# One edge tile in 32 fetched row by row from two other queues, and a rewritten opening stage, in a graph network kernel

## The chip, the cores and the metric

The kernel runs on one core of one Trainium2 chip. The metric is the device time of one execution in microseconds (us), lower is better. Three executions of the kernel before took 3380.55, 3380.83 and 3381.59 us.

## What is computed

A graph has 6250 nodes with 96 features and 206250 directed edges, sorted by destination, each with 32 edge features.

```python
neigh1 = mean_agg(x)          # mean of x[src] over the edges into each dst
neigh2 = mean_agg(neigh1)
x = layernorm(x + 0.5*neigh1 + 0.5*neigh2)
edge_input = concat([x[src], edge_attr])                      # 206250 x 128
messages = gelu(edge_input @ mW1 + mb1) @ mW2 + mb2
gates = sigmoid(gelu(edge_input @ gW1 + gb1) @ gW2 + gb2)
aggregated = segment_sum(messages * gates, dst)
update = gelu(concat([x, aggregated]) @ uW1 + ub1) @ uW2 + ub2
x = layernorm(layernorm(x + update) * ln_g + ln_b)
```

## The kernel before, in words

The edges lie in tiles of 128. Each engine has one instruction stream written out by hand; semaphores join them. The stages in order of time:

**Opening** (lines 1083 to 1205 on VectorE). It casts `dst` and `src`, finds for every group of three tiles (`QT`) the least destination, by a reduction, transposes (lines 671, 677) and spreading matmuls (lines 684, 690), and from it the keys `low`, `high`, `key` and `place_key` by which edges are counted. Its last step zeroes `acc` (line 1204) and raises `s_meta`, for which TensorE, SyncE and GpSimd wait. Meanwhile ScalarE (lines 982, 986) and GpSimd (lines 569, 574) split `x` into three bf16 parts, and GpSimd doubles `x_nm` (line 586).

**First pass** (`count_chunk`). 56 chunks of 24 tiles become count matrices: VectorE writes one-hot tiles `ol` (line 1274) and `okey` (line 1280), TensorE multiplies them (line 713), ScalarE moves the counts out of PSUM to four slabs in `room` (line 1002), TensorE multiplies slab and split `x` (line 720), SyncE stores the slabs. A smaller part of the edges is gathered by GpSimd from a table (line 596).

**Second pass** (`spread_chunk`). SyncE loads the stored slabs (`reload`, line 506), TensorE multiplies them with `neigh1`.

**Node phase.** The first normalisation, and a product per node that is stored as `hidden_table`, 6272 rows of 192 float32 (768 bytes).

**Third pass** (lines 895 to 934 on TensorE, 1036 to 1059 on ScalarE, 1576 to 1620 on VectorE, 629 to 640 on GpSimd, 519 to 525 on SyncE). 202 groups of 8 tiles run through a ring of four buffers (`RING`), so that 50 turns of four groups and two more make the pass. For each tile GpSimd gathers 128 rows of `hidden_table` with one indirect DMA (line 636), 1612 in all. In its order of one iteration VectorE adds the edge part to group g+2 (`add_node_part`, line 1581, two halves), takes the gate products of g+1 (lines 1588 to 1594), adds the window sum of g to `acc` (line 1540) and then raises `row_free`, and weighs g+1 (lines 1599, 1602). ScalarE takes the gelu of g+2 in two halves (line 1040) and the tanh of g+1 (line 1045). GpSimd's gather of group g+4 waits for `row_free` of group g. SyncE waits for the gather of g and refills `idx` (line 467) and, after the edge product, `ea_sb` (line 471).

```python
for t in range(tiles_of(g)):
    pool.indirect_dma_start(hid[:, k, t, 0:D2], None, hidden_table,
        bass.IndirectOffsetOnAxis(ap=idx[:, k, t:t + 1].bitcast(U32), axis=0),
    ).then_inc(pass3.gathered[k], 16)
```

**Last phase.** The update layers and both normalisations, by 7 chunks of nodes.

Of the kernel before, what the change touches and what calls it, by code (L numbers as in the profile page):

```python
# [5 lines left out]
ALU = mybir.AluOpType  # L6
# [5 lines left out]
U32 = mybir.dt.uint32  # L12
AX_X = mybir.AxisListType.X

P = 128
# [35 lines left out]
KWS = [-(-(b - a) * NT // 4) * 4 for a, b in SPANS]  # L51
# [14 lines left out]
FAR = 8192.0  # L66
XS = D + 2

assert NC * C == NT and (NG * GE - E) < GE and NW * W <= AW and N + WIN <= AW and NQ * QT <= NTILE
# [4 lines left out]
def bass_gnn(nc, x, src, dst, ea, w_node, w_edge, w_msg2, w_gate2, b_gate2, w_upd1x, w_upd1a, b_upd1,  # L74
# [4 lines left out]
    x3_tables = [nc.dram_tensor(f"x3_table{p}", [NP, 3 * XS], BF16, kind="Internal").ap() for p in range(2)]  # L79
    counts = nc.dram_tensor("counts", [NCC, P, NT * CW], F16, kind="Internal").ap()  # L80
# [4 lines left out]
    with ExitStack() as ctx:  # L85
# [71 lines left out]
        dst_i = within(0, NTILE, I32)  # L157
        src_i = within(NTILE, NTILE, I32)
        src_rows_i = within(2 * NTILE, 2 * GE, I32)[0:NG // 2, :].rearrange("g (h e) -> g h e", h=2)
        src_rows_f = within(2 * NTILE + 2 * GE, 2 * GE)[0:NG // 2, :].rearrange("g (h e) -> g h e", h=2)  # L160
        at0 = 2 * NTILE + 4 * GE
        neg_least = within(at0, NQ)
        least_red = within(at0 + NQ, 5)
        least_diag = within(at0 + NQ + 5, 5 * P).rearrange("p (q n) -> p q n", q=5)
        at1 = at0 + NQ + 5 + 5 * P
        base = within(at1, NQP)
        base_far = within(at1 + NQP, NQP)
        rel = within(at1 + 2 * NQP, NQP)
        wide = within(at1 + 3 * NQP, NQP)
        good = within(at1 + 4 * NQP, NTP)  # L170
        good_q = within(at1 + 4 * NQP + NTP, NQ)
        chunk_base = within(at1 + 5 * NQP + NTP, NCH)
        at2 = at1 + 5 * NQP + NTP + NCH
        any_wide = within(at2, 1)
        step_f = within(at2 + 1, CP)
        step_in = within(at2 + 1 + CP, CP)
        step_at = within(at2 + 1 + 2 * CP, CP)
        step_sum = within(at2 + 1 + 3 * CP, 1)
        iota_i = within(at2 + 2 + 3 * CP, 2 * KB, I32)
        step_i = within(at2 + 2 + 3 * CP + 2 * KB, CP, I32)  # L180
        picked = within(at2 + 2 + 4 * CP + 2 * KB, NQP)[0:CW, :].rearrange("p (c i) -> p c i", i=CP)
        low_i = within(2 * NTILE, NTILE, I32)
        src_less = within(2 * NTILE + 2 * GE, NTILE)
        assert at2 + 2 + 4 * CP + 2 * KB + NQP <= ROOM
# [13 lines left out]

        idx = sb("idx", [P, RING, GT], I32)
        ea_sb = sb("ea_sb", [P, RING, 2 * P])  # L200
        ext = sb("ext", [P, 2, NG])
# [6 lines left out]
        wide_slab = sb("wide_slab", [P, NT, QW], F16)  # L208
        gate_dot = sb("gate_dot", [P, GT])
# [39 lines left out]
        hot01_ps = psum[:, 6, 0:GT * W].rearrange("p (t w) -> p t w", t=GT)  # L249
        turned = slots[:, 0:C, :]  # L250
# [8 lines left out]
        s_pro = sem("s_pro")  # L259
        s_src_set = sem("s_src_set")  # L260
        s_src_turned = sem("s_src_turned")
        s_least = sem("s_least")
        s_least_turned = sem("s_least_turned")
        s_least_diag = sem("s_least_diag")
        s_least_spread = sem("s_least_spread")
        s_good = sem("s_good")
        s_good_summed = sem("s_good_summed")
# [33 lines left out]
        class CountPass:  # L301

            def __init__(self, name):
# [11 lines left out]
                self.w_added = sem(f"{name}_w_added")  # L315
                self.done = sem(f"{name}_done")

        count1, count2 = CountPass("c1"), CountPass("c2")

        class Gathered:  # L320

# [98 lines left out]
        def gathered_by(g, i):  # L420

            return 16 * (GT * i + tiles_of(g))
# [1290 lines left out]
```

## Time and profile before

| | us |
|---|---|
| median of three executions | 3380.83 |
| the profiled execution, own time | 3386.97 |
| its span, first to last instruction | 3385.2 |
| opening, to the first one-hot tile | 0 to 70.2 |
| first pass | 70.2 to about 772 |
| second pass | about 796 to 1200 |
| third pass, first gather to last | 1261.8 to 3283.7 |

Engines are PE (TensorE), PEld (its weight loads), DVE (VectorE), ACT (ScalarE), POOL (GpSimd) and SP (SyncE); SPq and POOLq are their DMA queues. In the timelines a row has start, duration, engine, line, operation, output <- input and, in brackets, the idle time before it and who ended it; "x6" is six instructions of that kind in a row.

### The profile page before, as it was taken

To read this page: it belongs to the slowest core of one execution; us is meant where nothing else is said; L and a number is where in the kernel's file an instruction comes from. 1 tells how busy PE (TensorE), PEld (TensorE's weight loads), DVE (VectorE), ACT (ScalarE), POOL (GpSimd) and SP (SyncE) were. 2 spreads that over 40 slices of the span, in tenths; PEclk is the share of its full clock that TensorE was granted. 3 is DMA by queue.
4 is the path that set the end of the run, shared out by engine and by line. 5 is a ranking of instruction groups with operands and counts; after the bars stand their busy time and mean duration, and the time that the engine had idled before them with its cause. 6 is when DMAs were issued, how large, how long until landed. Compare 5 with 4: busy or idle time off the path is not lost. (4 is left out here: it accounts for less than half of the span.)

```text
span 3385.2 us, 53315 instructions
## 1 busy us (share of the span) xinstructions
PE 2489.2 (74%) x15506; PEld 2109.9 (62%) x15507; DVE 2089.7 (62%) x4642; ACT 826.2 (24%) x1126; POOL 2275.0 (67%) x2262
## 2 busy tenths in 40 slices
PE   2999999998999966666666666666666666666655
PEld 1777777776777755565655656565656556565653
DVE  8999999995333364555555555555555555555557
ACT  2555555551000021211212121211212121211211
POOL 4665565504777627777777777777777777777765
PEclk6999999999999977777777676767777777767677
DMA  4644444416877713333333333333333333333321
GB/s 95 202 158 166 168 164 156 167 77 213 283 270 274 248 61 92 92 92 91 93 91 93 91 93 92 92 92 91 93 91 93 91 93 91 93 92 91 93 71 29
DMA packets 206842, 416.29 MB, mean 123 GB/s; under 512 B 76543, under 2 KB 158016, under 8 KB 193482
## 3 DMA queue, kind: packets, MB, share of 16 engines
q0 software_dynamic: 105024, 201.96, 23.2%
q1 hardware_dynamic: 101770, 213.75, 18.0%
q8 instruction: 23, 0.38, 0.0%
q14 instruction: 25, 0.20, 0.0%
HBM read 317.44 MB, written 98.09 MB: 123 GB/s over the span
## 5 line engine op out<-in xcount | busy, mean ns | idle before, releaser
L636 POOL DMA_INDIRECT room<-hidden_table,idx x1612 | 1530.7, 950 | 504.8 <-issue 491.2
L921 PE MATMUL psum<-w_edge_sb,ea_sb 128*128 128x192 f32 x3232 | 997.0, 495 | 527.7 <-DVE room L1581 526.1
L921 PEld LDWEIGHTS psum<-w_edge_sb,ea_sb 128*128 128x128 f32 x3232 | 921.4, 308 | 556.0 <-DVE room L1581 539.1
L1581 DVE TENSOR_TENSOR room<-room,psum 128x768 f32<-128x768 f32 x404 | 367.3, 951 | 662.8 <-DMA room<-hidden_table,idx 652.0
L720 PE MATMUL psum<-x,room 128*128 128x291 bf16 (+1 forms) x5488 | 763.4, 287 | 6.0 <-DVE x L1371 6.0
L596 POOL DMA_INDIRECT room<-x_table,row_index x480 | 532.3, 1109 | 306.5 <-issue 179.3
L1040 ACT ACTIVATE room<-room 128x768 f32<-128x768 f32 x404 | 340.6, 843 | 1406.2 <-DVE room L1581 1402.0
L720 PEld LDWEIGHTS psum<-x,room 128*128 128x128 f16 x5488 | 534.2, 97 | 163.9 <-DVE x L1371 7.3
L902 PE MATMUL psum<-room 128*97 128x64 f32 x3224 | 318.2, 252 | 201.5 <-DVE room L1602 201.5
L902 PEld LDWEIGHTS psum<-room 128*97 128x97 f32 x3224 | 295.2, 167 | 271.8 <-issue 212.3
L1002 ACT CAST room<-psum 128x784 f16<-128x784 f32 x448 | 361.9, 812 | 357.5 <-PE psum L713 357.1
L1280 DVE TENSOR_SCALAR okey<-iota_key,key_now 128x392 f16<-128x392 f16 (+2 forms) x1344 | 377.7, 343 | 5.2 <-PE psum L713 5.2
L713 PE MATMUL psum<-okey,ol 128*128 128x392 f16 (+2 forms) x2240 | 340.0, 282 | 40.9 <-DVE okey L1280 39.9
L713 PEld LDWEIGHTS psum<-okey,ol 128*128 128x128 f16 x2240 | 198.9, 97 | 113.9 <-issue 39.8
L1274 DVE TENSOR_TENSOR ol<-iota_lo,low_now 128x768 f16<-128x768 f16 x224 | 212.8, 950 | 4.2 <-PE psum L713 4.1
L1592 DVE TENSOR_REDUCE gate_dot<-psum 128x8 f32<-128x768 f32 x202 | 193.4, 957 | 7.0
L1588 DVE TENSOR_TENSOR psum<-room,psum 128x768 f32<-128x768 f32 x202 | 193.0, 955 | 0.1
L1540 DVE TENSOR_TENSOR acc<-acc,psum 97x64 f32 x202 | 44.8, 222 | 193.5 <-issue 191.0
L1528 DVE TENSOR_TENSOR psum<-psum,local 128x512 f32<-128x512 f32 x202 | 141.3, 700 | 28.9
L1602 DVE TENSOR_TENSOR room<-psum,gate 128x512 f32<-128x512 f32 x202 | 139.7, 691 | 21.0
L1248 DVE COPY summed<-psum 128x97 f32<-128x97 f32 (+1 forms) x112 | 28.5, 254 | 190.5 <-PE psum L720 182.3
L596 POOL DMA_INDIRECT t<-x_table,row_index x96 | 105.7, 1101 | 29.3 <-issue 29.3
(188 smaller groups left out, 1164.9 us busy)
## 6 DMA issues: line engine op xcount, KB each, us to landing
counts<-room SPq DMA_DIRECT2D x52, 1568.0 KB, 5.4
room<-counts SPq DMA_DIRECT2D x52, 1568.0 KB
ea_sb<-in_ea SPq DMA_DIRECT2D x202, 128.0 KB
room<-hidden_table,idx POOLq DMA_INDIRECT x1612
room<-x_table,row_index POOLq DMA_INDIRECT x480
hidden_table<-room SPq DMA_DIRECT2D x7, 672.0 KB, 3.5
x_table<-x SPq DMA_DIRECT2D x1, 3601.5 KB, 23.7
x_table<-x SPq DMA_DIRECT2D x7, 514.5 KB, 6.2
```

The source lines that it names most:

```text
L596: pool.indirect_dma_start(row_of(t), None, x3_tables[p], bass.IndirectOffsetOnAxis(ap=row_index[:, at:at + 1].bitcast(U32), axis=0),).then ...
L636: pool.indirect_dma_start(hid[:, k, t, 0:D2], None, hidden_table, bass.IndirectOffsetOnAxis(ap=idx[:, k, t:t + 1].bitcast(U32), axis=0),). ...
L713: mm = nc.tensor.matmul(psum[:, first + b, (a - b * BL) * NT:(e - b * BL) * NT], ol_t, okey_t[:, (a - lo) * NT:(e - lo) * NT], start=(t == ...
L720: mm = nc.tensor.matmul(psum[0:CW, bank, 0:3 * width], slab[:, t * CW:(t + 1) * CW], x3[:, t, :, 0:width], start=(t == 0), stop=(t == NT - 1))
L902: mm = nc.tensor.matmul(win_ps, rhs_rows(k, t), hot[:, t, :], start=(t == 0), stop=(t == tiles_of(g) - 1))
L921: mm = nc.tensor.matmul(pre_ps[h][:, t, :], ea_sb[:, k, h * P:h * P + P], w_edge_sb[:, t, :], start=True, stop=True)
L1002: nc.scalar.copy(slab[:, :, q * QW:(q + 1) * QW].rearrange("p h (b l) -> p h b l", b=2), counted(2 * (q % 2))).then_inc(evacuated, 1)
L1040: nc.scalar.activation(part, part, ACT.Gelu).then_inc(hidden_done, 1)
L1274: nc.vector.tensor_tensor(ol[:, T // OLT, :, :], iota_lo[:, :].unsqueeze(1).to_broadcast([P, OLT, P]), low_now[:, k % 2, T:T + OLT].unsque ...
L1280: nc.vector.tensor_scalar(okey[:, T % HOTS, 0:n_], iota_key[:, 0:n_], key_now[:, k % 2, T:T + 1], None, ALU.is_equal).then_inc(hot_set, 1)
L1581: nc.vector.tensor_tensor(part, part, pre_ps[h], ALU.add).then_inc(pre_added, 1)
L1592: nc.vector.tensor_reduce(gate_dot[:, :], prod_ps, AX_X, ALU.add).then_inc(gate_dotted, 1)
```

## The change

Two parts, in one diff.

**Third pass.** Of every turn of four groups, tile 0 of group 3 is no longer gathered by GpSimd. Its 128 rows come by 128 DMAs of one row each (768 bytes), into a tile of its own, `row_tile`. SyncE issues 72, 18 after each of its four refills; ScalarE issues 56, 14 after each of its four tanhs. The byte address of each row is read from a list in SBUF to a register, six (SyncE) or seven (ScalarE) registers with one load. The lists come by one small DMA per turn from `row_bytes`, which the second pass computes. VectorE waits for all 128, adds the row tile's edge part in an instruction of its own, and raises `row_tile_read`, for which both queues wait ahead of the next turn's rows. In the diff `row_by_row(k)` is 1 for k = 3 and otherwise 0; the first `fetch_rows` is SyncE's, and the last hunk is ScalarE's `group`, behind gelu(g + 2) and tanh(g + 1).

```diff
+SPR, SPB = 18, 6
+ACR, ACB = 14, 7
+ROWB = 2 * D * 4
-                for t in range(tiles_of(g)):
+                for t in range(row_by_row(k), tiles_of(g)):
...
             def add_node_part(g, k, i):
+                    t0_ = row_by_row(k) if h == 0 else 0
+                    if t0_:
+                        for q in range(RING):
+                            dve.wait_ge(row_in[q], 16 * (SPR + ACR) * (i + 1))
+                        nc.vector.tensor_tensor(hid[:, k, 0, 0:D2], row_tile, pre_ps[h][:, 0, :], ALU.add)\
+                            .then_inc(row_tile_read, 1)
+                        dve.wait_ge(row_tile_read, i + 1)
+                    part = hid[:, k, HALF * h + t0_:HALF * h + HALF, 0:D2]
...
+            def fetch_rows(q):
+                sp.nop(nofuse=True)
+                for first_row in range(q * SPR, (q + 1) * SPR, SPB):
+                    row_at = [sp.alloc_register(f"sp_row{next(row_names)}") for n in range(SPB)]
+                    sp.load(row_at, row_list_sp[:, first_row:first_row + SPB])
+                    for n in range(SPB):
+                        at = sp.snap(row_at[n], donate=True, min_val=0, max_val=(NP - 1) * ROWB)
+                        p = first_row + n
+                        sp.dma_start(row_tile[p:p + 1, :].bitcast(U8), hidden_bytes[:, bass.ds(at, ROWB)])\
+                            .then_inc(row_in[q], 16)
             def refill3(g, k, i):
...
+                if k == RING - 1:
+                    sp.wait_ge(row_tile_read, i + 1)
+                    sp.wait_ge(row_listed_sp, 16 * (i + 2))
+                fetch_rows((k + 1) % RING)
+                if k == RING - 2 and not isinstance(i, int):
+                    list_rows(i + 1)
...
...
             def group(g, k, i):
+                if k == 0:
+                    if not isinstance(i, int) or i < TURNS:
+                        fetch_rows(RING - 1)
+                    if not isinstance(i, int):
+                        list_rows(i + 1)
+                elif not isinstance(i, int):
+                    if k == 1:
+                        act.wait_ge(row_tile_read, i + 1)
+                        act.wait_ge(row_listed_act, 16 * (i + 2))
+                    fetch_rows(k - 1)
```

Ahead of the first turn ScalarE issues 42 rows before its first gelu, and SyncE 18. In the second pass VectorE gets two small instructions at chunk 1 (a cast and a multiplication by 768), SyncE stores `row_bytes` at `reload` of chunk 3, and the first four `ea_sb` loads move there from the opening, behind a wait for those two instructions.

**Opening.** The least and the greatest destination of every tile are now found on transposed tiles in PSUM; whether a group is too wide is decided on 15 columns, not on 1614. `src` is cast and turned back by ScalarE, which also zeroes `acc` in two halves. What remains on VectorE ahead of `s_meta` in full width:

```diff
-            step(nc.vector.memset(acc[:, :], 0.0))
+            nc.vector.tensor_scalar(dst_scaled[:, 0:NQ * QT], dst_f[:, 0:NQ * QT], float(NT), None, ALU.mult)
+            full = (NB - 1) * QT
+            for turned_, a, b in ((2, 0, 8), (3, 8, full)):
+                dve.wait_ge(s_dst_turned, turned_)
+                nc.vector.tensor_reduce(tile_min[:, a:b], dst_turned[:, a:b, :], AX_X, ALU.min)
...
+            nc.vector.tensor_reduce(tile_max[:, 0:full], dst_turned[:, 0:full, :], AX_X, ALU.max).then_inc(s_diag, 1)
...
+            dve.wait_ge(s_src_kept, 6)
+            step(nc.vector.tensor_scalar(scaled, src_f[:, 0:NQ * QT], P / 2 + 0.5, 1.0 / P, ALU.add, ALU.mult))
+            step(nc.vector.tensor_scalar(high_f, scaled, WHOLE, -WHOLE, ALU.add, ALU.add))
+            nc.vector.tensor_copy(high[:, 0:NQ * QT], high_f)
+            nc.vector.scalar_tensor_tensor(out=low[:, 0:NQ * QT], in0=high_f, scalar=-float(P), in1=src_f[:, 0:NQ * QT],
+                                           op0=ALU.mult, op1=ALU.add)
+            step(nc.vector.tensor_tensor(key[:, counted_tiles], high_f[:, counted_tiles], dst_scaled[:, counted_tiles],
+                                         ALU.add))
+            step(nc.vector.tensor_tensor(key_by[:, gq:, :], key_by[:, gq:, :],
+                                         base_spread[:, gq:].unsqueeze(2).to_broadcast([P, NQ - gq, QT]), ALU.add))
             dve.sem_inc(s_meta, 1)
...
+                        if isinstance(c, int) and c == 0:
+                            find_places()
+                        if isinstance(c, int) and c == 1:
+                            find_wide()
```

`find_places` (14 instructions, the widest 544 elements: `chunk_base`, `place_key`, `chunk_i`) and `find_wide` (9 instructions: the gathered tiles' keys, `n_group_i`, `any_i`) are run by VectorE inside the first pass, in the middle of chunks 0 and 1.

## Rows read from the trace of the kernel before

**Rows 1.** The page, part 1: busy time, share of the span, instructions of each engine.

```profile
PE 2489.2 (74%) x15506; PEld 2109.9 (62%) x15507; DVE 2089.7 (62%) x4642; ACT 826.2 (24%) x1126; POOL 2275.0 (67%) x2262
```

**Rows 2.** Busy time by stretch: opening, first, second and third pass.

```profile
0.00:60.00 60.00, 8.87 (x35) 6.94 (x36) 51.03 (x63) 11.22 (x15) 39.16 (x29) 0.66 0.36 90
...
300.00:420.00 120.00, 115.16 (x926) 85.78 (x924) 114.21 (x351) 61.95 (x77) 70.98 (x55) 1.00 0.47 162
...
2000.00:2600.00 600.00, 391.10 (x1917) 361.46 (x1915) 324.73 (x480) 117.81 (x180) 453.96 (x480) 0.73 0.35 92
```

**Rows 3.** The costliest group of the page.

```profile
L636 POOL DMA_INDIRECT room<-hidden_table,idx x1612 | 1530.7, 950 | 504.8 <-issue 491.2
```

**Rows 4.** Timeline of the third pass, one group, cut to what the sums use.

```profile
2201.59 0.30 ACT L1045 ACTIVATE gate_tanh<-gate_dot,half_b_gate 128x8 f32<-128x8 f32 x1 [1.02 <-DVE gate_dot L1592]
...
2206.39 0.95 POOL L636 DMA_INDIRECT room<-hidden_table,idx  x1 [0.30 <-issue]
2207.64 0.95 POOL L636 DMA_INDIRECT room<-hidden_table,idx  x1 [0.30 <-issue]
2207.91 1.82 DVE L1581 TENSOR_TENSOR room<-room,psum 128x768 f32<-128x768 f32 x2 [3.28 <-DMA room<-hidden_table,idx]
2207.94 0.33 SPq L467 DMA_DIRECT2D idx<-in_src  x1
2208.55 0.33 SPq L471 DMA_DIRECT2D ea_sb<-in_ea  x1
...
2211.63 0.30 ACT L1045 ACTIVATE gate_tanh<-gate_dot,half_b_gate 128x8 f32<-128x8 f32 x1 [1.02 <-DVE gate_dot L1592]
2211.74 0.70 DVE L1528 TENSOR_TENSOR psum<-psum,local 128x512 f32<-128x512 f32 x1
...
2213.37 0.22 DVE L1540 TENSOR_TENSOR acc<-acc,psum 97x64 f32 x1 [0.92 <-issue]
```

**Rows 5.** Timeline, start of the third pass: first and eighth gather, first addition.

```profile
1261.81 3.25 POOL L636 DMA_INDIRECT room<-hidden_table,idx  x1 [13.59 <-DMA hidden_table<-room]
...
1272.88 0.95 POOL L636 DMA_INDIRECT room<-hidden_table,idx  x1 [0.30 <-issue]
...
1275.61 1.82 DVE L1581 TENSOR_TENSOR room<-room,psum 128x768 f32<-128x768 f32 x2 [10.88 <-issue]
```

**Rows 6.** DMA issues of the page: KB each, median us from issue to landing.

```profile
idx<-in_src SPq DMA_DIRECT2D x202, 4.0 KB, 1.6
```

**Rows 7.** Timeline of SyncE's queue in the opening.

```profile
17.09 0.28 SPq L477 DMA_DIRECT2D w_msg_sb<-in_w_msg  x1
...
27.21 0.43 SPq L467 DMA_DIRECT2D idx<-in_src  x1
27.68 0.43 SPq L471 DMA_DIRECT2D ea_sb<-in_ea  x1
```

**Rows 8.** Timeline of VectorE in the opening.

```profile
5.51 1.00 DVE L1111 CAST local<-room 128x1616 f32<-128x1616 int32 x1 [1.42 <-DMA room<-in_dst]
...
10.40 0.68 DVE L1119 TENSOR_REDUCE room<-psum 128x4 f32<-128x512 f32 x1
...
16.58 1.84 DVE L1138 TENSOR_TENSOR key<-local,room 128x1614 f32<-128x1614 f32 x1
...
25.99 2.95 DVE L1148 SCALAR_TENSOR_TENSOR room<-local,room 128x1614 f32<-128x1614 f32 x1
...
31.84 1.33 DVE L1155 TENSOR_TENSOR room<-room 128x8 f32<-128x8 f32 x1
...
57.00 2.83 DVE L1192 TENSOR_TENSOR key<-local,room 128x1614 f32<-128x1614 f32 x1
...
70.24 0.96 DVE L1274 TENSOR_TENSOR ol<-iota_lo,low_now 128x768 f16<-128x768 f16 x1
```

**Rows 9.** Timeline of GpSimd in the opening: first and last piece of its work on `x`.

```profile
19.74 3.45 POOL L569 TENSOR_TENSOR t<-x_nm,x 128x672 f32<-128x672 f32 x2 [17.41 <-ACT x L982]
...
45.09 13.04 POOL L586 TENSOR_TENSOR x_nm<-x_nm 128x672 f32<-128x672 f32 x7
```

More of the change, by code:

```diff
@@ L177, in bass_gnn, with before @@
[L177 to L184, printed above, removed]
+        room_at = [0]
+        def before(n, dt=F32):
+            room_at[0] += n
+            return within(room_at[0] - n, n, dt)
@@ new lines, in bass_gnn @@
+        dst_i = before(NTILE, I32)
+        dst_scaled = before(NTILE)
+        src_rows_i = before(2 * GE, I32)[0:NG // 2, :].rearrange("g (h e) -> g h e", h=2)
+        src_rows_wide = before(2 * GE)
+        src_rows_f = src_rows_wide[0:NG // 2, :].rearrange("g (h e) -> g h e", h=2)
+        src_f = before(NTILE)
+        assert room_at[0] <= (SLABS - 1) * NT * CW // 2
+        room_at[0] = (SLABS - 1) * NT * CW // 2
+        dst_last = [before(GLAST * QT) for way in range(2)]
+        tile_min = before(NB * QT)
@@ L187, in bass_gnn @@
+        group_rel = before(NQ)
+        any_wide = before(1)
+        batch_far = before(GTURNS * CP)
+        step_f = before(CP)
+        step_in = before(CP)
+        step_at = before(CP)
+        step_sum = before(1)
+        step_i = before(CP, I32)
+        iota_i = src_f[:, 0:2 * KB].bitcast(I32)
+        assert room_at[0] <= SLABS * NT * CW // 2
         HW = D2 + 1
@@ L353, in bass_gnn @@
         pass3 = EdgePass("p3")
+        row_src = sem("row_src")
+        row_scaled = sem("row_scaled")
+        row_kept = sem("row_kept")
+        row_listed_sp = sem("row_listed_sp")
+        row_listed_act = sem("row_listed_act")
+        row_in = [sem(f"row_in{q}") for q in range(RING)]
+        row_tile_read = sem("row_tile_read")
         ea_loaded = [sem(f"ea_loaded{k}") for k in range(RING)]
@@ L761, in wide_pairs @@
                         with pe.If(m > 1), pe.Fori(1, m):
-                            before = pe.snap(more, min_val=0, max_val=NQ * NQW)
-                            pe.wait_ge(ps.w_hot, before + 1)
-                            pe.wait_ge(ps.w_added, before + 1)
+                            before = pe.snap(more, min_val=0, max_val=2 * NQ * NQW)
+                            pe.wait_ge(wide.hot, before + 1)
+                            pe.wait_ge(wide.added, before + 1)
                             for t in range(QT):
@@ new lines, in _ @@
+            step(nc.vector.tensor_reduce(tile_min[0:GLAST, full:], dst_turned[0:GLAST, full:, :], AX_X, ALU.min))
+            step(nc.vector.tensor_reduce(group_base, tile_min.rearrange("p (q t) -> p q t", t=QT), AX_X, ALU.min))
+            for q in range(NB):
+                n_ = min(P, NQ - q * P)
+                last = nc.vector.tensor_scalar(group_diag[0:n_, q, 0:n_], ident[0:n_, 0:n_], group_base[0:n_, q:q + 1],
+                                               -float(NT), ALU.mult, ALU.mult)
@@ L1209, in _ @@
             column = dve.alloc_register("dve_column")
+            dve.reg_mov(more, 0)
+            dve.reg_mov(wides, 0)
             def copy_keys(c, parity):
```

447 lines of the change are left out of this document (274 added, 173 removed).

## The prediction

> **What bounds the kernel.** I began with the busy shares: no engine has more than 74% of the span [rows 1], so the bound changes from stage to stage and the table by stretch must be read [rows 2]. In the opening VectorE alone is busy, 51 of 60 us, while TensorE has 9. In the first pass TensorE has 115 of 120 us and VectorE 114; TensorE, at its full clock there, is bound, and VectorE is just behind. In the third pass nobody seems full: TensorE 391 of 600, VectorE 325, ScalarE 118, GpSimd 454. But GpSimd's gathers have 0.30 us of issue between them and nothing else [rows 3]: 950 ns busy, started every 1.25 us [rows 4]. Eight make 10.03 us, and VectorE's additions come 10 us apart and wait 3.3 us for the gathered rows. GpSimd's queue therefore sets the pace of the longest stage, 2022 of 3385 us.
>
> **Third pass, what is removed.** One gather in 32, for 50 turns. The start spacing in steady state is 1.254 us, so a turn falls from 32 x 1.254 = 40.1 to 31 x 1.254 = 38.9 us, and 50 turns give 62.7 us, if nothing else takes longer than 38.9 us per turn.
>
> **SyncE's queue.** Per turn it issues 72 rows, 8 refills, one list and 12 register loads. No row-sized DMA from a register is in the trace. Nearest are refills of the third pass: 0.33 us each, and 0.61 us from start to start with a wait and address arithmetic between [rows 4]. Back to back in the opening they are 0.43 us, started every 0.47; a weight load with 97 rows took 0.28 [rows 7]. So one row costs between 0.32 (0.28 and the 0.04 gap) and 0.61 us. I take 0.37, the refill of the same stage with the bare gap, since its form (address from a register) is the nearest and the row needs no multiplication. A register load has no row either; VectorE's gap of 0.92 us before line 1540 holds two [rows 4], so 0.4 to 0.45 us each, 0 to 0.9 as bounds. A turn: 72 x 0.37 = 26.6, refills 4 x (0.61 + 0.33 + 0.1) = 4.2, loads 12 x 0.42 = 5.0, list and branch 0.6: 36.4 us. That is 2.4 us under 38.9. Solved for the row, the queue keeps pace up to 0.40 us and gives back the entire gain of the pass at 0.42. This is a thin margin, and it is where the prediction may fail.
>
> **When the last quarter lands.** SyncE's fourth quarter for group G (the one with the row tile) starts when group G-1 has been gathered. Until G is gathered are 7 gathers, 8.8 us. It needs refills 1.0, 18 x 0.37 = 6.7, loads 1.3, landing 1.6 [rows 6]: 10.6 us, so 1.8 us late. This lateness is paid by slack. A group's last gather lands 1.8 us after the instruction's end (1272.88 + 0.95 to 1275.61 [rows 5]), so the next group's issue begins 1.5 us before the addition and the one after it at +8.6 us; it needs the `row_free` that comes 5.7 us after an addition (2207.91 to 2213.59 [rows 4]). The spare is 2.8 us, and VectorE's own idle time is 3.3. So 1.8 us of lateness costs nothing.
>
> **ScalarE's queue.** 56 rows, 8 loads, a list: 20.7 + 3.4 + 0.4, with 12 activations whose execution adds 8.0: 32 us, under 38.9. Its fourth quarter stands behind the tanh of two groups earlier, which ends 4.0 us after the addition of G-1 (2207.91 to 2211.93 [rows 4]). In strict order it lands at 4.0 + 14 x 0.37 + 0.8 + 1.6 = 11.6 us, 2.8 us late: exactly the spare. Strict order is the upper bound; an issue that needn't wait for the tanh is the lower and costs nothing. I take zero. The Trainium skill (Advanced Engine Details and Errata, Sequencer Loop and Engine Queue Depths) says that a compute instruction is pushed to a queue, 8 deep on ScalarE, waits there, and later instructions are read meanwhile; by it the rows leave well before the tanh runs and this term is 0. No row of this trace shows it.
>
> **VectorE in the pass.** One more addition of a quarter of the width (0.3 us) and its write, five waits: +0.6 us per turn, inside 3.3 us of idle time; if that cover went, 30 us. DMA traffic: the rows carry the bytes that the gather carried.
>
> **Start of the pass.** ScalarE's 42 first rows take about 42 x 0.37 + 2.5 = 18 us from 1261, when it waits for its first gelu until 1276 anyway; 3 us late, inside the ring's lead of four groups: 0, at most 5.
>
> **Opening.** VectorE's steps ahead of `s_meta`, from rows of like size [rows 8]: constants 2.1 to 6.1 us; cast of `dst` 1.0; `dst_scaled` and three short ones 1.5; reductions from PSUM at 0.68 per 512 elements, 3456 elements (1536 twice and 384), 4.6; about 1.9 of waiting for TensorE's 18 transposes; diagonals 1.0, columns 1.1: near 17.2. Spreading matmuls as now, 2.5, diagonals 1.0: near 20.5. Then six wide ones: three at 1.0, 2.95, 1.5, 1.9: 9.4. ScalarE's two clears (6 us), cast and copies of `src` end near 18 and lie beside. So `s_meta` falls near 30 us, 31 with waits, and the first one-hot tile at 31 instead of 70.2: 39 us earlier. Three things are given back. `find_places` and `find_wide` stand in VectorE's order in chunks 0 and 1, where it has no spare: 4.9 + 4.2 = 9.1 us bare, 16 as upper bound; I take 12.5. And GpSimd's 21 instructions on `x` (19.7 to 58.1 us [rows 9]) now run beside chunks 0 to 2. Beside them VectorE's instructions stretch: 8 elements took 1.33 us, and one shape 2.83 instead of 1.84 [rows 8]. Over the opening I count about 12 us of stretch; three quarters, 9 us, move into the first pass. TensorE, bound from chunk 2 on, absorbs 2. Opening: 39 - 12.5 - 9 + 2 = 19 us gained; bounds 8 and 31.
>
> **Second pass.** SyncE's wait at `reload` of chunk 3 holds the slab loads about 6 us, beside the two short casts of VectorE; four slabs are in hand, so 1 us, bounds 0 and 7.
>
> **Sum.** -62.7 - 19 + 1 = -81 us. Against the profiled execution's 3387 us that is 3306; its time is 6 us over the median, so against the median of 3380.8 it is 3300.
>
> **Rivals.**
> 1. The row tile comes later than the spare covers (either queue a little dearer, strict order on ScalarE, or landing over 1.6 us). With a row at 0.41 to 0.45 on ScalarE in strict order each turn grows 0.5 to 1.2 us: the pass gains 38 to 0, total 3325 to 3365. For: both sums of lateness end near the spare. Against: 3 us more of VectorE idle. Chance 0.16.
> 2. Slower: SyncE's issue becomes the bound. Its price is the row: at 0.47 (the opening's spacing [rows 7]) a turn is 72 x 0.47 + 9.8 = 43.6 us, 3.5 over now, +175 us for the pass, 3537 in total. It decides from 0.42 us for the pass and from 0.43 for the kernel, as the opening pays some. For: that spacing is in the trace. Against: the same DMAs took 0.33 in this pass. Chance 0.14.
> 3. Both queues share one descriptor generator. 137 issues a turn at 0.33 make 45.2 us: +255 us, 3617. No row shows two such queues at once. Chance 0.06. The Trainium skill (Perfetto Trace Analysis, DMA Instruction, HWDGE) describes such a block as shared by two sequencers and locked for each DMA; by that rule the change loses, and nothing in the trace tests it.
> 4. The opening gives nothing, since counting is held by the split of `x` or by stretch: 3318. For: GpSimd's split ends at 45. Against: it is needed from chunk 1. Chance 0.06.
>
> **How the numbers follow.** The forecast has 0.58, with 3283 to 3312 as its own range, from the opening's bounds. A measurement of this kernel can tell about 0.2%, 6.8 us, from no change. Faster: 0.58 + 0.06 + 0.12 of rival 1 = 0.76. Same: 0.04 of rival 1 and 0.01 of rival 2 = 0.05. Slower: 0.13 + 0.06 = 0.19. The range goes from 3283 to 3420; beyond are rival 3 and most of rival 2, 0.17, and 0.02 below.
>
> **What would show it.** Right: gathers 1.25 us apart with no gap at the group's edge, additions of four groups 38.9 us apart, 1562 gathers, row issues of SyncE 0.37 us apart, the first `ol` near 31 us, chunks 0 and 1 longer by 5 to 8 us. Wrong: gathers waiting for VectorE once a turn (rival 1 or 2; it is 2 if SyncE's queue has no gap), issues stretched where both queues are active (3), VectorE waiting in chunk 0 or 1 (4).

## The result, and the profile after

The changed kernel took 3681.0 us (median of 4 runs, 3678.6 to 3684.9) where the kernel before took 3381.2: a ratio of 1.0887, 95% interval [1.0870, 1.0904]. It is 300 us slower; the forecast was 81 faster. Three stages moved. The first one-hot tile stands at 30.8 us (before: 70.2). The third pass nevertheless starts late, with its first gather at 1298.2 against 1261.8. From there to the last gather it takes 2276.4 us against 2021.0. So two losses have to be found. The third pass starts 36.4 us later, where the forecast had it 18 earlier: some 55 us, and as VectorE's loop of the first pass shows below, they are lost there. The third pass itself is 255 us longer.

The page of the profile after, the lines that answer to [rows 1], [rows 3] and [rows 6], with two groups of VectorE and the queue that brings in instructions:

```profile
PE 2452.1 (67%) x15525; PEld 2071.2 (56%) x15526; DVE 2083.2 (57%) x4707; ACT 810.5 (22%) x1135; POOL 2208.9 (60%) x2212
...
q14 instruction: 85, 0.70, 0.1%
...
L739 POOL DMA_INDIRECT room<-hidden_table,idx x1562 | 1477.8, 946 | 814.2 <-issue 814.2
...
L1801 DVE TENSOR_TENSOR room<-key,psum 128x192 f32<-128x192 f32 x50 | 17.7, 355 | 508.3 <-DMA key<-hidden_table 508.3
...
L1478 DVE TENSOR_TENSOR ol<-iota_lo,low_now 128x768 f16<-128x768 f16 x224 | 215.6, 963 | 44.4 <-issue 44.1
...
key<-hidden_table SPq DMA_DIRECT2D x3600, 0.8 KB
key<-hidden_table ACTq DMA_DIRECT2D x2800, 0.8 KB
```

There are 50 gathers fewer, as meant, but GpSimd's idle time ahead of them rose from 505 us [rows 3] to 814. VectorE waits 508 us, some 10 in each turn, for the row tile. No engine's busy time grew: each is busy for a smaller share than before, which says that the bound is something that does not count as busy.

**Third pass.** The timeline of VectorE in the kernel after, the additions of the row tile; then that of GpSimd, its one gather in that turn with more than 0.4 us ahead of it:

```profile
2207.24 0.35 DVE L1801 TENSOR_TENSOR room<-key,psum 128x192 f32<-128x192 f32 x1 [10.45 <-DMA key<-hidden_table]
...
2252.12 0.35 DVE L1801 TENSOR_TENSOR room<-key,psum 128x192 f32<-128x192 f32 x1 [9.87 <-DMA key<-hidden_table]
```

```profile
2213.90 0.94 POOL L739 DMA_INDIRECT room<-hidden_table,idx  x1 [7.02 <-issue]
```

A turn takes 45 us, not 38.9, and GpSimd stands for 7 us of it. The timeline of SyncE's queue in the same turn (a row with x18 is 18 DMAs and what stands between them), and the single forms of its two lines between 2000 and 2600 us (least, median and greatest duration in ns):

```profile
2206.97 0.36 SPq L533 DMA_DIRECT2D ea_sb<-in_ea  x1
2208.74 8.44 SPq L605 DMA_DIRECT2D key<-hidden_table  x18
2217.85 0.36 SPq L529 DMA_DIRECT2D idx<-in_src  x1
2218.49 0.36 SPq L533 DMA_DIRECT2D ea_sb<-in_ea  x1
2220.51 1.92 SPq L605 DMA_DIRECT2D key<-hidden_table  x6
```

```profile
L601 SPq TENSOR_LOAD <-key x160: 877/1244/1551, 1999.1 to 2599.2; - x160
```

```profile
L605 SPq MOVE key<-hidden_table x954: 29/29/38, 2000.7 to 2598.9; - x191
L605 SPq DMA_DIRECT2D key<-hidden_table x954: 227/228/307, 2000.7 to 2599.0; - x191
```

SyncE's queue has no idle time: from the refill to the rows stand 1.4 and 1.7 us, and that is a register load and the instructions around it. Of a turn of 45 us it has 0.4 us in gaps of more than 0.15. A row costs 0.23 us, started every 0.32, less than the 0.37 of the forecast. A load of six registers costs 0.88 to 1.55, mean 1.23, where the forecast had 0.42. Twelve a turn are 14.7 us in place of 5.0.

**First pass.** VectorE's timeline at the end of one turn of its loop, in the kernel after:

```profile
147.29 0.27 DVE L1442 TENSOR_TENSOR acc<-acc,psum 97x112 f32 x1 [0.57 <-issue]
151.54 0.96 DVE L1478 TENSOR_TENSOR ol<-iota_lo,low_now 128x768 f16<-128x768 f16 x1 [3.98 <-issue]
```

The gap stands at the loop's back branch, in every turn, and waits for no engine. It is the 44.1 us of "issue" on the page's L1478. Queue q14 carries the instructions: 85 packets of 8 KB, where the page of before has 25. Nearly all of the new ones fall into the first pass, five a turn. Up to the last back branch, 11 turns take 54.9 us each on the mean, 50.1 before.

### The profile page after: what moved, and what is told of

It is laid out like the page before. It is cut to its first block and busy times, and to the rows that moved or that the text cites. A ratio compares the mean times of both kernels' runs of the same rounds, so it can differ in the third digit from the quotient of the medians.

```text
span 3676.8 us, 67967 instructions
## 1 busy us (share of the span) xinstructions
PE 2452.1 (67%) x15525; PEld 2071.2 (56%) x15526; DVE 2083.2 (57%) x4707; ACT 810.5 (22%) x1135; POOL 2208.9 (60%) x2212
## 5 line engine op out<-in xcount | busy, mean ns | idle before, releaser
L739 POOL DMA_INDIRECT room<-hidden_table,idx x1562 | 1477.8, 946 | 814.2 <-issue 814.2
L1042 PE MATMUL psum<-w_edge_sb,ea_sb 128*128 128x192 f32 x3232 | 899.7, 457 | 731.2 <-DVE room L1805 727.1
L1042 PEld LDWEIGHTS psum<-w_edge_sb,ea_sb 128*128 128x128 f32 x3232 | 830.6, 281 | 754.8 <-DVE room L1805 736.1
L1181 ACT ACTIVATE room<-room 128x768 f32<-128x768 f32 x404 | 324.2, 837 | 1821.5 <-DVE room L1805 1440.4
L1023 PE MATMUL psum<-room 128*97 128x64 f32 x3224 | 361.1, 272 | 314.9 <-DVE room L1826 314.9
L1805 DVE TENSOR_TENSOR room<-room,psum 128x768 f32<-128x768 f32 (+1 forms) x404 | 357.0, 925 | 357.8 <-DMA room<-hidden_table,idx 345.1
L1023 PEld LDWEIGHTS psum<-room 128*97 128x97 f32 x3224 | 335.8, 186 | 381.9 <-issue 325.6
L1485 DVE TENSOR_SCALAR okey<-iota_key,key_now 128x392 f16<-128x392 f16 (+2 forms) x1344 | 390.6, 353 | 8.2 <-PE psum L833 7.4
L833 PE MATMUL psum<-okey,ol 128*128 128x392 f16 (+2 forms) x2240 | 350.8, 287 | 61.9 <-DVE okey L1485 61.2
L1801 DVE TENSOR_TENSOR room<-key,psum 128x192 f32<-128x192 f32 x50 | 17.7, 355 | 508.3 <-DMA key<-hidden_table 508.3
L1478 DVE TENSOR_TENSOR ol<-iota_lo,low_now 128x768 f16<-128x768 f16 x224 | 215.6, 963 | 44.4 <-issue 44.1
```

Of the source, the lines that this page charges most:

```text
L833: mm = nc.tensor.matmul(psum[:, first + b, (a - b * BL) * NT:(e - b * BL) * NT], ol_t, okey_t[:, odd + (a - lo) * NT:odd + (e - lo) * NT], ...
L1023: mm = nc.tensor.matmul(win_ps, rhs_rows(k, t), hot[:, t, :], start=(t == 0), stop=(t == tiles_of(g) - 1))
L1042: mm = nc.tensor.matmul(pre_ps[h][:, t, :], ea_sb[:, k, h * P:h * P + P], w_edge_sb[:, t, :], start=True, stop=True)
L1181: nc.scalar.activation(part, part, ACT.Gelu).then_inc(hidden_done, 1)
L1478: nc.vector.tensor_tensor(ol[:, T // OLT, :, :], iota_lo[:, :].unsqueeze(1).to_broadcast([P, OLT, P]), low_now[:, k % 2, T:T + OLT].unsque ...
L1485: nc.vector.tensor_scalar(okey[:, T % HOTS, 0:n_], iota_key[:, from_:from_ + n_], key_now[:, k % 2, T:T + 1], None, ALU.is_equal).then_inc ...
```

## Experiments

"Turn" is the third pass's period for four groups: the last gather's start less the first's, less 14 us for the last groups, over 50. Kernels with fixed addresses leave out which rows are fetched.

| run | what differs | us | ratio to before [95%] | turn, us |
|---|---|---|---|---|
| before | | 3381 to 3386 | | 40.1 |
| after | | 3681.0 | 1.0887 [1.0870, 1.0904] | 45.2 |
| e1 | after, no rows | 3421.3 | 1.0115 [1.0098, 1.0132] | 40.1 |
| e2 | after, loop moved back | 3621.0 | 1.0705 [1.0688, 1.0723] | 45.2 |
| e3 | after, fixed addresses | 3388.9 | 1.0020 [1.0011, 1.0030] | 39.4 |
| e4 | before, loop pushed | 3436.8 | 1.0160 [1.0143, 1.0177] | 40.1 |
| e5 | e2, no rows | 3361.2 | 0.9939 [0.9922, 0.9956] | 40.0 |
| e6 | e2, 18 and 14 registers a load | 3503.3 | 1.0360 [1.0343, 1.0378] | 42.8 |
| e7 | e2, 2 registers a load | 4285.2 | 1.2670 [1.2648, 1.2691] | 58.5 |
| e8 | e6, ScalarE's last quarter earlier | 3432.6 | 1.0149 [1.0132, 1.0166] | 41.4 |
| e9 | e2, fixed, ScalarE earlier | 3308.1 | 0.9771 [0.9755, 0.9787] | 38.9 |
| e10 | e8, 17 and 15 rows | 3490.5 | 1.0309 [1.0292, 1.0326] | 42.6 |
| e11 | e8, 16 and 16 rows | 3313.3 | 0.9787 [0.9771, 0.9804] | 39.0 |
| e12 | e2, SyncE's addresses fixed | 3459.8 | 1.0215 [1.0198, 1.0232] | 42.0 |
| e13 | e11, lists 8 bytes on | 3523.3 | 1.0411 [1.0395, 1.0427] | 43.2 |
| e14 | e8, 20 and 12 rows | 3332.9 | 0.9846 [0.9832, 0.9859] | 39.4 |
| e15 | e11, 4 registers a load | 3450.5 | 1.0199 [1.0184, 1.0215] | 41.8 |
| e16 | after, 16 and 16, one load | 3466.6 | 1.0243 [1.0228, 1.0259] | 40.9 |
| e17 | e11, ScalarE as in after | 3408.7 | 1.0079 [1.0062, 1.0095] | 41.1 |

### The parts of the change alone

**e1, the opening alone.** No tile is fetched row by row:

```
-            return 1 if k == RING - 1 else 0
+            return 0
```

(and the calls of `fetch_rows` and `list_rows` go.)

> The changed kernel with its new opening, and the third pass as it was: all 32 tiles of a turn are gathered by GpSimd, and no row is fetched by registers. Theory: the change loses in two places that have nothing to do with each other. In the first pass VectorE's loop stops for 3.5 us at its back branch in each of 11 turns (some 44 us), which eats the opening's gain: the third pass of the changed kernel starts 36.4 us late (1298.2 against 1261.8). The third pass itself then takes what it took before, so this kernel stands at about 3381 + 36 = 3417 (3408 to 3427). Rival, my prediction's own reading: the opening is worth 19 us wherever the rows are not fetched, and what is late in the first pass comes from the rows' set-up: 3362. Second rival: the delay of the first pass costs nothing at the end, 3381.

Measured 3421.3: the theory. The third pass is as before; the new opening alone makes the kernel 39 us slower.

**e2, the loop moved back.**

```
-            for free in (*pass3.row_free, pass3.window_added, pass3.more_added):
-                dve.sem_inc(free, 1)
+            for free in (*pass3.row_free, pass3.window_added, pass3.more_added):
+                pool.sem_inc(free, 1)
...
```

> The changed kernel with the 25 semaphore increments of its opening taken from VectorE's stream and issued by GpSimd, so that VectorE's first-pass loop stands 25 instructions earlier in its program (at or ahead of where the kernel before has it; the change had pushed it 17 later). Nothing else is different. Theory: the stop at the loop's back branch is a fetch of instructions that the loop's new place brings, and goes away: the 64 instruction DMAs of the first pass fall back to about 10, the turn of four chunks from 54.4 to 50.2 us, and the time from 3681 to about 3637 (3625 to 3645). Rival: the stop comes from the opening's new order (GpSimd's gathers start 24 us earlier and stand beside VectorE otherwise); the loop's place is nothing to it, and the time stays within 8 us of 3681.

The page of this run, and VectorE's timeline at the same place of the loop:

```profile
q14 instruction: 30, 0.25, 0.0%
...
L1478 DVE TENSOR_TENSOR ol<-iota_lo,low_now 128x768 f16<-128x768 f16 x224 | 215.9, 964 | 4.2 <-PE psum L848 4.1
```

```profile
148.24 0.27 DVE L1442 TENSOR_TENSOR acc<-acc,psum 97x112 f32 x1 [0.57 <-issue]
148.95 0.96 DVE L1478 TENSOR_TENSOR ol<-iota_lo,low_now 128x768 f16<-128x768 f16 x1 [0.44 <-PE psum L848]
```

The stop is gone, and 60 us with it, more than the 44 expected. The gap is 3.9 to 4.1 us in place of 0.4, but a turn grows by 5.1 (49.8 to 54.9). The branch is taken back 11 times, which makes 56 us; the other 4 of the 60 are not found, and in the two traces the third pass differs by as much (2276.4 and 2272.4 us). That TensorE and ScalarE drain behind VectorE and have to be filled again is my reading of the 1.5 us by which a turn grows more than its gap; no run separates it.

**e4, the same from the other side.** Twenty increments of an unused semaphore stand ahead of the loop of the kernel before:

```
+            for _n in range(20):
+                dve.sem_inc(s_unused, 1)
```

> The kernel before with 20 increments of a semaphore that nobody waits for put ahead of VectorE's first-pass loop, which so stands 20 instructions later (the change had pushed it 17). Theory: the place of the loop alone brings the stop: some 44 instruction DMAs more in the first pass, the turn of four chunks from 50.2 to 54.3 us, 11 turns x 4.1 = 45, and the time goes from 3381 to about 3426 (3415 to 3432). Rival: the place is nothing; 20 increments of some 0.05 us are 1 us, 3382.

Measured 3436.8, 11 more than expected, again from the turns (55.1 us each, 50.1 before). VectorE's timeline there and the page:

```profile
162.42 0.27 DVE L1241 TENSOR_TENSOR acc<-acc,psum 97x112 f32 x1 [0.72 <-issue]
166.19 0.96 DVE L1277 TENSOR_TENSOR ol<-iota_lo,low_now 128x768 f16<-128x768 f16 x1 [3.49 <-issue]
```

```profile
q14 instruction: 80, 0.66, 0.1%
```

Counting VectorE's records in the traces (one for each instruction that the trace has), the loop's first back branch is record 558 before, 575 after, 550 in e2 and 578 in e4, and the loop's body has 321. The stop is there at 575 and 578 and not at 550 and 558. So it is the place of the code and nothing that it does. The Trainium skill (Runtime: NRT & Kernel Launch, Instruction fetch mechanics) says that instructions come in blocks of 256, that two blocks are held at a time on engines other than TensorE, and that a taken branch whose target is not held must fetch it first. The four runs agree with it: by that rule a loop of 321 has room in two blocks at some places and needs three at others, and five packets more come in each turn where the stop is. A record's number is not its address, so which block holds what is not shown. The exact edge, which lies between 558 and 575, was not looked for.

**e5, the opening alone without that stop.**

> The new opening alone, with VectorE's first-pass loop back in its old place (the 25 increments are GpSimd's), and no rows fetched by registers. Theory: the two losses are apart, so what the move gave with the rows (3681.0 to 3621.0, 60 us) it gives without them: 3421.3 - 60.0 = 3361 (3354 to 3368), 0.6% under the kernel before; the means of the first pass then start 18 us ahead of before, as my prediction had it. Rival: the 60 us were only there because the rows' set-up stands in the first pass; without it the stop at the back branch costs 11 x 4.1 = 45 and the time is 3376.

Measured 3361.2, 20 us under before, with the first pass ending 18.9 us earlier.

### What SyncE's queue is full of

**e3, rows from constant addresses.**

```
-                    sp.load(row_at, row_list_sp[:, first_row:first_row + SPB])
...
-                        sp.dma_start(row_tile[p:p + 1, :].bitcast(U8), hidden_bytes[:, bass.ds(at, ROWB)])\
+                        sp.dma_start(row_tile[p:p + 1, :].bitcast(U8), hidden_bytes[:, p * 37 * ROWB:(p * 37 + 1) * ROWB])\
```

(the same on ScalarE)

> The changed kernel with the same 128 row DMAs in a turn, each from a constant address: no register is loaded (left out: which rows are fetched; the lists are still brought in). Theory: of SyncE's turn of 45.1 us the 12 register loads are 14.7, so its queue falls to about 31 us, under GpSimd's 31 x 1.254 = 38.9, and the third pass goes by GpSimd again: 50 x (45.1 - 38.9) = 310 us less, about 3371 (3355 to 3390). Rival 1, the issue of 72 row DMAs is itself the bound (my prediction's rival of 0.47 us a row, or a shared generator): 72 x 0.47 + 4.8 = 38.6 or more, and with what the addresses cost the turn stays above 43, 3570 or more. Rival 2, the row tile still comes late by what the strict order of ScalarE costs, 2 to 3 us a turn: 3470 to 3520.

Measured 3388.9. The 128 row DMAs are all there, and 292 us are gone: issuing the rows is not what bound the kernel, loading their addresses was. The turn is 39.4 us, 0.5 over the forecast. VectorE's timeline, ScalarE's and SyncE's, show what is left:

```profile
2209.75 0.35 DVE L1795 TENSOR_TENSOR room<-key,psum 128x192 f32<-128x192 f32 x1 [3.56 <-DMA key<-hidden_table]
```

```profile
2200.28 1.71 ACT L1178 ACTIVATE room<-room 128x768 f32<-128x768 f32 x2 [7.34 <-DVE room L1799]
2203.01 0.30 ACT L1183 ACTIVATE gate_tanh<-gate_dot,half_b_gate 128x8 f32<-128x8 f32 x1 [1.02 <-DVE gate_dot L1810]
2203.02 4.07 ACTq L1197 DMA_DIRECT2D key<-hidden_table  x14
```

```profile
2200.35 5.41 SPq L602 DMA_DIRECT2D key<-hidden_table  x18
```

SyncE's last quarter is issued by 2205.8, ScalarE's by 2207.1, and ScalarE's first row stands 0.01 us behind the start of the tanh. ScalarE had idled for 7.3 us up to 2200.28 and issued none of those rows in it.

**e12, only SyncE's addresses constant.**

> The changed kernel with the loop moved back (3621.0) and SyncE's 72 rows from constant addresses, with ScalarE's 56 still through registers, seven in a load (left out: which rows SyncE fetches). Theory: SyncE's queue alone sets the turn of 45.1 us; without its loads the turn falls to GpSimd's 38.9 plus what the tile comes late by. That was 0.65 us a turn with no load on ScalarE; the two loads of its last quarter add up to 3.6 us: 3329 to 3510, likeliest 3480. Rival: ScalarE's queue is as full as SyncE's (its turn has 14.3 us of loads too), and the time stays above 3570.

Measured 3459.8: SyncE was the bound of the changed kernel, and behind it ScalarE's loads make the tile late (GpSimd has one gap of 3.4 us in a turn, at the median, where the others have 0.30).

**e6 and e7, other numbers of registers in a load.** `SPB` and `ACB` are 18 and 14 in e6, 2 and 2 in e7.

> As the changed kernel with the loop moved back (3621.0), with the registers of a quarter loaded by one instruction: 18 at a time by SyncE and 14 by ScalarE, in place of 6 and 7. Theory A, a load has a price of its own (1.25 us) whatever it fills: four loads in place of 12 take 10 us off SyncE's turn, its queue falls to 35 us, GpSimd is the bound again at some 39.5 us as with the fixed rows, and the time is 3621 - 50 x (45.1 - 39.5) = 3340 (3325 to 3355). Theory B, the price goes by register (14.7 us / 72 = 0.20 us each): nothing moves, 3621 (3610 to 3635). In between, SyncE stays the bound at 45.1 less what the loads give.

> As the changed kernel with the loop moved back (3621.0), with two registers in a load, on both queues: 36 loads in a turn on SyncE in place of 12. Theory A (a price by load, 1.25 us): 24 loads more are 30 us more in SyncE's turn, 75 us, and 50 turns make 3621 + 1500 = 5120. Theory B (by register, 0.20 us): 3621. If a load takes a + b x n, this run and the one with one load in a quarter give both.

Neither theory: 3503.3 and 4285.2. SyncE's loads in e6:

```profile
L601 SPq TENSOR_LOAD <-key x56: 1553/2730/3887, 2005.8 to 2597.5; - x56
```

The loads alternate between 1.57 and 3.88 us. The quarters begin at bytes 0, 72, 144 and 216 of the list; the first and third are multiples of 16, and the others are not.

**e8, ScalarE's last quarter one group earlier.**

```
                     fetch_rows(k - 1)
+                    if k == RING - 1:
+                        fetch_rows(k)
```

(it goes from `k == 0`, and all four quarters are fetched ahead of the loop)

> One load in a quarter, the loop moved back, and ScalarE's last quarter of rows asked for one group earlier (behind its third quarter, not behind the activations of the group in which the tile is added). With rows of fixed addresses the tile came 3.6 us late for VectorE and GpSimd's gathers stopped by 0.65 us once in a turn. Theory: the strict order of ScalarE's work is what makes the tile late, so this kernel is under the one with one load by 50 x 0.65 = 32 us: 3308 (3295 to 3325). Rival: 28 rows in one place hold up the activations of the next group (28 x 0.29 = 8 us against the 7.6 us that ScalarE idles there), and the stop only moves: within 8 us of the one with one load, or above it.

Measured 3432.6. That is 71 under e6, twice the 32 expected, as ScalarE's load of its last quarter (3.2 us, at byte 168) stood on that way too. The 3308 expected had counted on 3340 for e6 and was missed by far; ScalarE's order and the dear loads both cost.

**e10 and e11, other splits.** `SPR, SPB` and `ACR, ACB` are 17, 17 and 15, 15 in e10; all 16 in e11.

> One load in a quarter, the loop moved back, ScalarE one group ahead (3432.6), and the rows split 68 and 60 in place of 72 and 56. Theory: SyncE's queue is what bounds the turn of 41.5 us; a row less in each quarter takes 4 x (0.32 + 0.13) = 1.8 us off its turn, GpSimd's 39 us becomes the bound again, and the time is 3432.6 - 50 x 1.8 = 3343 (3330 to 3355). Rival: ScalarE's turn is as long as SyncE's by now (28 rows in one place held its activations up by 14 us), so four rows more on it cost what SyncE gains: 3425 or more.

> As the split 68 and 60, with 64 and 64 rows. Theory: SyncE's turn is 38 us and no bound any more; what is left is GpSimd at 39 or ScalarE, whose turn grows to some 38 to 39 us: 3315 to 3350, with the split 68 and 60 within 15 us. Rival, ScalarE is the bound: slower than the split 68 and 60 by 4 x 0.45 x 50 = 90 us.

One row less in a quarter made it 58 us slower (e10), two less 119 us faster (e11). e10 missed its theory (3343), and e11's had the two kernels within 15 us of each other; they lie 177 apart. SyncE's loads in e10, then in e11:

```profile
L601 SPq TENSOR_LOAD <-key x57: 1352/3662/3746, 2003.9 to 2599.7; - x57
```

```profile
L601 SPq TENSOR_LOAD <-key x61: 1133/1163/1221, 2008.7 to 2593.4; - x61
```

With 17 only one load in four begins at a multiple of 16 bytes; with 16 all do. e11 beats both kernels, by 2.1% and 10%. In it the tile is barely waited for (VectorE's timeline):

```profile
2144.88 0.35 DVE L1801 TENSOR_TENSOR room<-key,psum 128x192 f32<-128x192 f32 x1 [0.65 <-DMA key<-hidden_table]
2183.82 0.35 DVE L1801 TENSOR_TENSOR room<-key,psum 128x192 f32<-128x192 f32 x1 [0.15 <-DMA key<-hidden_table]
```

**e13, the place alone.**

```
-        row_list_sp = key[0:1, 2 * D2:2 * D2 + RING * SPR].bitcast(I32)
+        row_list_sp = key[0:1, 2 * D2 + 2:2 * D2 + 2 + RING * SPR].bitcast(I32)
```

(the same for ScalarE's)

> The kernel with 64 and 64 rows (3313.3), with both lists of row addresses standing 8 bytes further on in their buffer. Nothing else differs. Theory: a load takes 0.28 us, 0.22 more for each four registers that lie in one aligned group of 16 bytes, and 0.20 for each register that doesn't; so each load of 16 goes from 1.16 to 0.28 + 16 x 0.20 = 3.5 us, SyncE's turn grows by 4 x 2.3 = 9.3 to 42 us, and the time is that of the split 68 and 60: 3490 (3460 to 3510). Rival: the price goes by the count of registers (16 is a good one, 17 and 18 are not), and the place is nothing: 3313 (3305 to 3322).

```profile
L601 SPq TENSOR_LOAD <-key x56: 3432/3460/3516, 1998.0 to 2590.9; - x56
```

Each load of 16 went from 1.16 to 3.46 us (3.48 expected) and the kernel from 3313 to 3523, 33 more than expected. The expectation had counted SyncE's turn alone. The largest of VectorE's waits between 1400 and 3100 us (us in total, times, longest) shows the rest:

```profile
DVE gate L1823 <- ACT gate_tanh L1201: 404.5, 78, 8.5
```

In e11 that wait has 139.3 us, and in e13 VectorE does not wait for the tile at all: ScalarE's loads grew as well (1.20 to 3.64), and 32 rows with two such loads in one place hold up its activations.

A rule fits the loads on SyncE. A load that begins at a multiple of 16 bytes takes 0.28 us, 0.22 for each full four registers and 0.20 for each one left over. A load that begins elsewhere takes 0.28 and 0.20 for every register, also for those that lie in a whole aligned group further on, as 12 of the 16 do in e13. It gives 1.36 for 17 aligned and 3.68 not (measured 1.36, 3.67), 1.56 and 3.88 for 18 (1.57, 3.88), 0.90 and 1.48 for 6 (0.95, 1.50), 0.68 for 2 (0.73 at either place), 1.38 for 20 (1.38), 0.50 for 4 (0.55). The loads of 4 and 20 were measured after the rule stood in e13's expectation. In the kernel after, half of SyncE's loads of six begin at a multiple of 16 bytes: these take 0.88 to 1.06 us, the others 1.43 to 1.60. The Trainium skill (Runtime: NRT & Kernel Launch, Instruction fetch mechanics) has some 200 ns for each register of a load from HBM. These lists lie in SBUF; the runs have the same price where a load does not begin at a multiple of 16 bytes, and 0.22 us for four registers where it does.

**e15, four registers in a load.**

> The kernel with 64 and 64 rows (3313.3), with four registers in a load in place of 16. Theory (by aligned groups of four): a load takes 0.28 + 0.22 = 0.50 us, 16 in a turn are 8.0 in place of 4.7 on each queue, SyncE's turn stays some 36 us, under GpSimd's 39, and the time rises by no more than the tile comes later: 3313 to 3335. Rival (a price by register where not all 16 are taken at once): 0.28 + 4 x 0.20 = 1.08 us a load, 17.3 in a turn, SyncE's turn at 45 us: 3600.

The load costs nearly what was expected, 0.55 us for 0.50, and the time does not: 3450.5, 137 over e11. What was not counted is what stands around a load. ScalarE's 16 rows with three loads among them take 7.63 us and without 5.00, so 0.88 for a load of 0.58. Its 32 rows in one place then take 16.1 us, the activations behind them wait 16.4, and ScalarE sets the pace: VectorE waits for its tanh and never for the tile.

**e14, 80 and 48 rows.**

> The best version so far (64 and 64 rows, one load in a quarter, loop moved back, ScalarE one group ahead: 3313.3), with 80 rows by SyncE and 48 by ScalarE, both still multiples of four in a quarter. Theory: SyncE has room (turn of some 33 us; 16 rows more make 38.5) and ScalarE's 28 to 32 rows in one place fall to 24, so that its activations are held up less and GpSimd's stop of 0.65 us a turn shrinks: 3295 to 3313. Rival: SyncE at 80 x 0.322 + 4 x 1.4 + 8 = 39.4 us is the bound by a little: 3313 to 3340.

Measured 3332.9: the rival. SyncE's queue has only 1.6 us of gaps over 0.15 us in a turn left, where e11 has 7.6. The split 64 and 64 stays the best of those measured.

### What ScalarE's order costs

**e9, the change without all three costs.**

> The changed kernel without the three costs that the runs so far name: the loop moved back (60 us by two pairs of runs), rows from constant addresses (left out: which rows are fetched), and ScalarE's last quarter asked for one group earlier, so that the tile is not late. Theory: with fixed rows alone the time was 3388.9; the move takes 60 off, and the stop of 0.65 us a turn in GpSimd's gathers another 32: 3297 (3288 to 3306), which is what my prediction came to (3300) from the same terms, so nothing else was missed. Rival: another limit stands behind these (VectorE's extra addition, contention of 128 small DMAs), GpSimd's turn stays over 39.3 us, and the time over 3310.

Measured 3308.1, just above the theory's 3306, turn 38.9: nothing else of size is hidden in the third pass.

**e16, the changed kernel with only its four numbers changed**, and **e17**, the same with the loop moved back.

> The changed kernel as it is (loop where it stands, ScalarE's order as it is), with only its four numbers changed: 16 rows in a quarter on each engine, 16 registers in a load. Theory: the dear loads were the whole of the third pass's loss; left are the stop of VectorE's loop (60 us) and the late tile (3388.9 - 60 - 3308.1 = 21 us by two runs): 3313.3 + 60 + 21 = 3394 (3380 to 3412), 0.4% over the kernel before. Rival: the order of ScalarE, with its cheaper loads still ahead of its rows in the last quarter, holds GpSimd up by 1.2 us a turn more: 3455.

> The kernel with 64 and 64 rows, 16 registers in a load and the loop moved back (3313.3), with ScalarE's last quarter back in its old place, behind the activations of the group in which the tile is added. It differs from the kernel with only its four numbers changed (3466.6) by the loop's place alone, and from the fastest one by ScalarE's order alone. Theory: the two costs add up, 60 us for the loop's place and the rest for ScalarE's order, so the time is 3466.6 - 60 = 3407 (3399 to 3415), and ScalarE's strict order, which my prediction took at zero, is worth 93 us. Rival: the stop of GpSimd's gathers in the third pass is set by something that the first pass leaves behind (the clock, the order of the chunks), and the time is 3340 or less.

e16 missed its theory (3394) and came near its rival, at 3466.6: I had carried over the 21 us that ScalarE's order costs with fixed rows. e17 gave 3408.7, so the loop's place is 57.9 us here and ScalarE's order 95.4. VectorE's timeline in e16, the addition of the group ahead and of the tile, shows the size:

```profile
2195.89 1.82 DVE L1805 TENSOR_TENSOR room<-room,psum 128x768 f32<-128x768 f32 x2 [3.15 <-DMA room<-hidden_table,idx]
2207.98 0.35 DVE L1801 TENSOR_TENSOR room<-key,psum 128x192 f32<-128x192 f32 x1 [5.32 <-DMA key<-hidden_table]
```

The tile is added 12.1 us after the group ahead, where the gathers would allow some 8.8, and GpSimd loses 2.1 us a turn on the mean.

## Why the prediction was wrong, by its steps

The way from 3681 to 3313 has three steps: the loop's place 60.0 us (e2), register loads and split together 212.3 (e2 to e17), ScalarE's order 95.4 (e17 to e11). 13 us are left to the forecast of 3300.

- **SyncE's register load, 0.42 us: wrong, and this decided the sign.** It was read from a gap of VectorE that held two loads of one register, and taken for a load of six, with 0.9 as the upper bound. A load's time grows with its registers and with where it begins. The load of six measured 1.23, 14.7 a turn in place of 5.0. "A register load has no row either" was not so; the trace of before has this, by source line:

```profile
L1534 DVEq TENSOR_LOAD <-n_win_i x202: 300/307/321, 1299.7 to 3297.8; - x101
```

  One register alone takes 0.31 us there, so a price by register was a rival to name. Even the upper bound would have made a turn of 36.4 + 5.8 = 42.2 us, and it was not carried into a rival.
- **A row at 0.37: too dear.** 0.32 on SyncE. The budget of 36.4 less 3.5 for the rows, plus 9.7 for the loads, is 42.6; the other 2.6 us of the 45.2 stand around the loads and refills.
- **Rival 2 named the right queue with the wrong price.** "SyncE's issue becomes the bound" came true with GpSimd's stop and a queue without a gap, as the last section of the prediction asked. But it was priced and conditioned on the row. The turn forecast for it, 43.6, is near.
- **Rival 3, a shared generator: refuted as priced.** In e9 both queues issue all 137 DMAs within a turn of 38.9 us; at the rival's 0.33 us for each, one after the other, they would need 45.2. That sum alone does not settle it, as a row takes less than 0.33. The rows do, by overlapping without growing. In the kernel after, 1035 of SyncE's 3600 rows run for more than 0.1 us beside one of ScalarE's, and their median is 0.228 us; the 1678 with none of ScalarE's starting within 0.4 us have the same. Two timelines of e11, ScalarE's and SyncE's, show it too. SyncE's 16 rows take 5.13 us beside ScalarE's 32, and 5.13 again at 2185.58, where ScalarE issues none before 2189.15:

```profile
2168.58 11.87 ACTq L1218 DMA_DIRECT2D key<-hidden_table  x32
```

```profile
2175.89 5.13 SPq L605 DMA_DIRECT2D key<-hidden_table  x16
2185.58 5.13 SPq L605 DMA_DIRECT2D key<-hidden_table  x16
```

  So the lock of the Trainium skill's rule, which the prediction names beside this rival, costs nothing that these rows show.
- **ScalarE's fourth quarter, taken at zero: wrong.** Strict order was the bound that held; e3 shows the row behind the tanh, and not in the idle time ahead of it. The rule of the Trainium skill named there does not hold here for a DMA behind an activation that waits. The strict estimate, 11.6 us after the group ahead, was close to the 12.1 of e16. The spare of 2.8 us was too large: on the mean of the turns the tile comes 1.6 us past the 8.8 in e3 and 3.4 in e16, and GpSimd loses 0.6 and 2.1 of it, which leaves 1.0 to 1.3 us of spare. The whole is 95 us by e17, 21 with fixed rows. This is rival 1's mechanism, and the 95 are more than its 25 to 65.
- **VectorE +0.6 a turn, hidden: right.** The addition took 0.35 us, and in e9 and e11 the turn is GpSimd's.
- **The third pass's gain of 62.7: right in kind.** e11 has 40.1 - 39.0, 56 us over 50 turns.
- **The opening's 19 us: right in sum, 20.1 by e5, and lost in the kernel as it was.** The first tile came at 30.8 (31 forecast). Of the 40.6 us by which e5's tile is ahead, 24.4 are given back by the first back branch (21.5 forecast) and 2.5 won again behind it (2 forecast), so the parts were near too; rival 4 is out. What I left out is that the opening's own instructions push the first-pass loop along VectorE's stream: 17 records, 60 us. That is outside the bounds of 8 to 31, and the profile of before shows the loop's period but not how near it stood to an edge.
- **The second pass, 1 us:** too small to tell apart. VectorE's first step behind the loop stands 36.2 us late (772.5 and 808.7) and the third pass starts 36.4 late.

## What to carry to other kernels

Cost an instruction that fills several registers by its registers, from a row with as many. Put address lists at multiples of 16 bytes, with counts that are multiples of four, so that every load begins at such a place; here the place alone separated 3523 from 3313 us. After any edit ahead of a long loop, look at the gap at its back branch and at the instruction queue's packets: a few increments moved elsewhere were worth 60 us. ScalarE's queue issued its DMAs only when the activation ahead had started, so put them ahead of the wait whose slack they need.

## What the runs showed of the hardware that was not expected

- A load of 16 registers takes 1.16 us from a multiple of 16 bytes and 3.46 us from 8 bytes further on (e11, e13). On ScalarE it is 1.20 and 3.64.
- A loop of 321 records costs 5 us more per turn when it stands 17 or 20 records later, with a gap of 3.3 to 4.1 us at each back branch (after, e4).
- ScalarE issued no DMA across an activation whose inputs were not there, in 7.3 us of idle time (e3), yet within 0.01 us of the tanh's start.
